# Cross-attention pipeline: fixed PSUM homes for three slots, and another order of the cycle

### What does this kernel compute?

```python
def _L0_xattn_ref(x, context, Wq, Wk, Wv, Wo, bo):   # x normalised (1,512,512), context (1,8192,384)
    q = x @ Wq                                       # 16 heads of 64
    k = context @ Wk
    v = context @ Wv
    ...
    sim = jnp.einsum('bhid,bhjd->bhij', q, k) * SCALE
    attn = jax.nn.softmax(sim, axis=-1)
    out = jnp.einsum('bhij,bhjd->bhid', attn, v)
    ...
    return out @ Wo + bo
x = x + _L0_xattn_ref(_layernorm(x, axis=-1), ctx_768, ...)
```

### Which lines change?

Slots keep one home each: SA for scores a and afterwards keys and values, SB for scores b and the row of maxima, MAX for both maxima. The cycle on TensorE becomes maximum 1, scores a, scores b, maximum 2, keys, values, row of maxima, and both weighted sums of the cycle before. Values are projected for the block of the cycle itself. VectorE evicts keys and values in the cycle that made them, behind both reductions. ScalarE converts the keys ahead of the first high part. The cycles of the lead-in take the slots in turn.

```diff
+        SA, SB, MAX = slot
...
-            return 0 <= c + 1 < BLOCKS
+            return 0 <= c < BLOCKS          # has_v
...
                 def cycle(c):
                     p, j = at_pair(c)
+                    unit = 2 * (c + M_AHEAD)
+                    if has_m(c):
+                        pe.wait_ge(k_hi, (unit // 4) * 2 + 2)
+                        pe.wait_ge(m_red, unit)
+                        maxima(unit, MAX)
                     if has_s(c):
                         if j == 0:
                             pe.wait_ge(mr_set, p + 1)
                             pe.wait_ge(q_lo, p + 1)
-                        if has_m(c - 1):
-                            pe.wait_ge(m_red, 2 * (c - 1 + M_AHEAD) + 1)
-                        else:
-                            pe.wait_ge(v_done, c)
+                        if has_k(c - 1):
+                            pe.wait_ge(k_lo, c + K_AHEAD)
+                        if c == 0:
+                            pe.wait_ge(m_red, unit)
+                        pe.wait_ge(v_done, c)
+                        scores(c, 0, SA)
                         if has_r(c - 1):
                             pe.wait_ge(mr_set, p + 2)
-                        scores(c, 0, role(0, c))
-                        if has_m(c - 1):
-                            pe.wait_ge(m_red, 2 * (c - 1 + M_AHEAD) + 2)
-                        else:
-                            pe.wait_ge(exp_done, 2 * c - 1)
-                        scores(c, 1, role(1, c))
+                        pe.wait_ge(exp_done, 2 * c)
+                        scores(c, 1, SB)
                     if has_m(c):
-                        pe.wait_ge(k_lo, min(c + K_AHEAD, BLOCKS))
-                        pe.wait_ge(v_done, c + 1)
-                        maxima(2 * (c + M_AHEAD), role(2, c))
+                        pe.wait_ge(m_red, unit + 1)
+                        maxima(unit + 1, MAX)
+                    if has_v(c):
                         pe.wait_ge(exp_done, 2 * c + 1)
-                        maxima(2 * (c + M_AHEAD) + 1, role(0, c))
-                    if c >= 2:
-                        weigh(2 * c - 3)
-                    if j != 1 and 1 <= c <= BLOCKS:
+                        if has_k(c):
+                            project_keys(c + K_AHEAD, SA[:, 0])
+                        project_values(c, SA[:, 1])
+                    if has_r(c):
+                        pe.wait_ge(exp_done, 2 * c + 2)
+                        max_row(p + 1, SB)
+                    if 1 <= c <= BLOCKS:
                         weigh(2 * c - 2)
-                    if has_r(c):
-                        if has_m(c):
-                            pe.wait_ge(m_red, 2 * (c + M_AHEAD) + 1)
-                        else:
-                            pe.wait_ge(v_done, c + 1)
-                        max_row(p + 1, role(2, c))
-                    if has_k(c) or has_v(c):
-                        pe.wait_ge(exp_done, 2 * c + 2)
-                    if has_k(c):
-                        project_keys(c + K_AHEAD, role(1, c)[:, 0])
-                    if has_v(c):
-                        project_values(c + 1, role(1, c)[:, 1])
-                    if j == 1 and c <= BLOCKS:
-                        weigh(2 * c - 2)
+                        weigh(2 * c - 1)
...
                 def cycle(c):                # ScalarE
-                    exp(2 * c, role(0, c))
-                    exp(2 * c + 1, role(1, c))
+                    exp(2 * c, SA)
+                    exp(2 * c + 1, SB)
+                    if has_k(c):
+                        keys_high(c + K_AHEAD, SA[:, 0])
                     probabilities_high(2 * c)
-                    if has_k(c):
-                        keys_high(c + K_AHEAD, role(1, c)[:, 0])
                     probabilities_high(2 * c + 1)
                     weights_high(c)
...
                 def cycle(c):                # VectorE
                     p, j = at_pair(c)
-                    if c >= 1 and has_k(c - 1):
-                        keys_low(c - 1 + K_AHEAD, role(1, c - 1)[:, 0])
-                    if has_v(c - 1):
-                        values(c, role(1, c - 1)[:, 1])
                     if has_m(c):
-                        reduce_maxima(2 * (c + M_AHEAD), role(2, c))
+                        reduce_maxima(2 * (c + M_AHEAD), MAX)
                     if has_o(c):
                         normalise(p - 1)
                     if has_m(c):
-                        reduce_maxima(2 * (c + M_AHEAD) + 1, role(0, c))
-                    row_and_weights(c)
+                        reduce_maxima(2 * (c + M_AHEAD) + 1, MAX)
+                    if has_k(c):
+                        keys_low(c + K_AHEAD, SA[:, 0])
+                    if has_v(c):
+                        values(c, SA[:, 1])
+                    row_and_weights(c, SB)
```

More of the change, by code:

```diff
@@ L185, in cross_attention, with early_slot @@
         Q_AFTER = {1: 0, 3: 1, 6: 2, 9: 3, 12: 4, 15: 5, 18: 6, 21: 7}
-        def role(i, c):
-            return slot[(i - c) % S_SLOTS]
+        SA, SB, MAX = slot
+        def early_slot(unit):
+            return slot[unit % S_SLOTS]
         def has_k(c):
@@ L394, in early_cycle @@
                                 pe.wait_ge(m_red, unit - 2)
-                            if c == -1 and n == 1:
+                            if has_r(c - 1):
                                 pe.wait_ge(mr_set, 1)
-                            maxima(unit, role(2 + n, c))
+                            maxima(unit, early_slot(unit))
                     if has_r(c):
-                        pe.wait_ge(m_red, 2 * (c + M_AHEAD) + 1)
-                        max_row(0, role(2, c))
+                        pe.wait_ge(m_red, 2 * (c + M_AHEAD))
+                        max_row(0, early_slot(2 * (c + M_AHEAD) + 2))
                     g = c + K_AHEAD
@@ L410, in early_cycle @@
                         project_queries(Q_AFTER[g], O[:, early_bank(g, 1)])
-                    if has_v(c):
-                        pe.wait_ge(m_red, 2 * (c + M_AHEAD))
-                        project_values(c + 1, role(1, c)[:, 1])
                 def turn_queries():
@@ L464, in cycle @@
-                    if has_v(c):
-                        project_values(c + 1, role(1, c)[:, 1])
-                    if j == 1 and c <= BLOCKS:
-                        weigh(2 * c - 2)
+                        if has_k(c):
[5 more added lines that the diff above has]
+                    if 1 <= c <= BLOCKS:
+                        weigh(2 * c - 2)
+                        weigh(2 * c - 1)
@@ L636, in early_cycle @@
                         for n in range(2):
-                            reduce_maxima(2 * (c + M_AHEAD) + n, role(2 + n, c))
+                            reduce_maxima(2 * (c + M_AHEAD) + n, early_slot(2 * (c + M_AHEAD) + n))
                     keys_low(g, O[:, early_bank(g, 0)])
@@ L644, in early_cycle, with row_and_weights @@
                         queries_low(Q_AFTER[g], O[:, early_bank(g, 1)])
-                    row_and_weights(c)
-                def row_and_weights(c):
+                    row_and_weights(c, early_slot(2 * (c + M_AHEAD) + 2))
+                def row_and_weights(c, W):
                     p, j = at_pair(c)
@@ L651, in row_and_weights @@
                     if has_r(c):
-                        set_rows(p + 1, role(2, c))
+                        set_rows(p + 1, W)
                     weights_low(c)
```

### What does the profiler show before the change?

How to read it: one execution, slowest core, us unless ns; L and a number is a source line. 1 busy time by engine, 2 the same in 40 slices (tenths; PEclk the granted TensorE clock), 3 DMA queues, 4 the chain that set the end, 5 groups by cost and what they waited for, 6 DMA issues and landing times. The chain is left out here.

```text
span 2084.3 us, 59712 instructions
## 1 busy us (share of the span) xinstructions
PE 1938.7 (93%) x26364; PEld 1291.2 (62%) x26364; DVE 1202.6 (58%) x1758; ACT 1312.4 (63%) x1603; POOL 1172.1 (56%) x576
## 2 busy tenths in 40 slices
PE   6879999999999999999999999999999987768998
PEld 3446666766766676667666766776677753454444
DVE  5885656656655665566566666665531126576453
ACT  5647666666676666666667666666788825564442
POOL 4426667666676666666666766766789940120000
PEclk9999999999999999999999999999999999788999
DMA  6300000000000000000000000000003100004310
GB/s 213 106 5 2 6 6 2 2 6 6 3 2 6 6 2 6 6 2 3 6 6 2 2 6 2 2 2 2 2 23 103 39 2 18 4 2 142 121 60 21
DMA packets 32172, 49.83 MB, mean 24 GB/s; under 512 B 2728, under 2 KB 18216, under 8 KB 31920
## 3 DMA queue, kind: packets, MB, share of 16 engines
q1 hardware_dynamic: 31920, 46.06, 6.9%
HBM read 43.96 MB, written 1.05 MB: 22 GB/s over the span
## 5 line engine op out<-in xcount | busy, mean ns | idle before, releaser
L294 POOL TENSOR_TENSOR pl<-p,ph 128x1024 f16<-128x1024 f32 x512 | 1089.2, 2131 | 476.1 <-ACT ph L534 476.1
L600 DVE TENSOR_REDUCE cmx<-slot 128x2 f32<-128x1024 f32 x512 | 603.7, 1221 | 251.9 <-PE slot L337 251.9
L527 ACT ACTIVATE p<-slot 128x1024 f32<-128x1024 f32 x512 | 496.4, 1021 | 167.3 <-PE slot L353 167.3
L534 ACT ACTIVATE ph<-p 128x1024 f16<-128x1024 f32 x512 | 535.5, 1054 | 0.0
L377 PEld LDWEIGHTS pv<-vt,ph 128*128 128x128 f16 x4096 | 378.5, 97 | 71.3 <-issue 52.5
L377 PE MATMUL pv<-vt,ph 128*128 128x65 f16 x4096 | 413.6, 195 | 3.0 <-POOL pl L294 3.0
L379 PE MATMUL pv<-vt,ph 128*128 128x64 f16 x4096 | 412.0, 196 | 0.0
L381 PE MATMUL pv<-vt,pl 128*128 128x65 f16 x4096 | 410.6, 194 | 0.0
L381 PEld LDWEIGHTS pv<-vt,pl 128*128 128x128 f16 x4096 | 383.2, 100 | 0.0
L379 PEld LDWEIGHTS pv<-vt,ph 128*128 128x128 f16 x4096 | 382.6, 98 | 0.0
L326 PE MATMUL slot<-w_hl,store 128*128 128x128 f16 x4608 | 299.6, 219 | 0.3 <-ACT p L527 0.3
(11 more groups left out here) (180 smaller groups left out, 1723.9 us busy)
## 6 DMA issues: line engine op xcount, KB each, us to landing
store<-in_ctxT SPq DMA_DIRECT2D x32, 384.0 KB, 3.8
store<-in_L_ffn_w_in SPq DMA_DIRECT2D x8, 1024.0 KB, 7.5
store<-in_L_ffn_w_out SPq DMA_DIRECT2D x8, 1024.0 KB, 5.5
store<-in_L_xattn_Wo SPq DMA_DIRECT2D x1, 2048.0 KB, 9.0
w_raw<-in_wk_pairs SPq DMA_DIRECT2D x8, 192.0 KB, 2.4
w_raw<-in_wv_pairs SPq DMA_DIRECT2D x8, 192.0 KB, 2.3
p<-in_x SPq DMA_DIRECT2D x1, 1024.0 KB, 5.5
k_high<-in_L_xattn_Wq SPq DMA_DIRECT2D x1, 1024.0 KB, 9.0
```

Source lines behind the costliest of these rows:

```text
L294: nc.gpsimd.tensor_tensor(PL[:, k % P_RING], p32[:, k % P32_RING], ph[:, k % P_RING], ALU.subtract).then_inc(pl_ready, 1)
L527: nc.scalar.activation(p32[:, k % P32_RING], W[:].rearrange("p h n -> p (h n)"), ACT.Exp, scale=EXP_SCALE).then_inc(exp_done, 1)
L534: nc.scalar.activation(ph[:, k % P_RING], p32[:, k % P32_RING], ACT.Copy).then_inc(ph_ready, 1)
L600: nc.vector.tensor_reduce(cmx[:, p % 2, :, 2 * (b % 2) + unit % 2, b // 2], W[:], X_AXIS, ALU.max).then_inc(m_red, 1)
```

### How long did it take before?

| what | value |
|---|---|
| time, median of 3 runs | 2087.42 us (2082.76 to 2087.95) |
| profiled execution: its own time, its span | 2086.07 us, 2084.3 us |
| busy TensorE (matmuls) | 1938.7 us, 93% |
| busy ScalarE, VectorE, GpSimd | 1312.4, 1202.6, 1172.1 us |
| stretch 340 to 1460 us, TensorE busy | 1086.37 of 1120.00 us, clock 0.99 |
| stretch 1580 to 1700 us (no keys or maxima), TensorE busy | 114.26 of 120.00 us, clock 0.97 |
| exponentials start to start, steady cycle | 6.04 us |
| exponentials start to start, cycle without keys and maxima | 4.41 us |

### Faster or slower?

Change in run time: -2.1%.

The changed kernel took 2039.33 us (median of 4 runs, 2037.58 to 2043.83) against 2085.66 us for the kernel before: ratio 0.9786, 95% interval 0.9774 to 0.9798. That is 46 us less by the medians and 42 to 47 us by the interval, outside the predicted range.

A forecast was written before the change was run, and what follows sets the result against it. TensorE was taken to set the steady cycle of 6.04 us. The terms summed as 2087.4 - 20 (splits) - 3 (maximum rows) + 13 (drain) = 2077 us; the prediction was 2078 us, range 2060 to 2096.

The forecast's parts named there:

- regular cycle: Steady cycle on TensorE: same wait for the first exponential, same cover and following work, so 6.04 us again, 0 for some 218 cycles.
- weight splits: VectorE queue, thirteen times: keys and values evicted first, split delays only maximum 1's reduction; 1.5 us saved each, 20 in all.
- row of maxima: TensorE, seven times: the maximum rows no longer stand ahead of scores a; 3 us saved.
- remaining stall: TensorE at maximum 2, whose wait for maximum 1's reduction the split prolongs after the change: about 1.7 us estimated.
- part of the slow matmuls: TensorE behind the new split stall: some slow matmuls remain, making 2.3 us lost per split together with the stall.
- the old loss: Kernel before, per split: TensorE still for 2.42 us, then maximum to next scores 5.72 against 4.30 us; together about 3.8 us.
- Drain: Cycles without maxima: values wait for the first exponential, about 0.38 us idle in each of 35 cycles of 4.41 us; 13 us added.

### Why was the prediction wrong?

It forecast 2078 us, 9 us less; the kernel took 2039 us. The direction was right. The step that failed outright put the regular cycle at no change; the saving on the weight splits was sized too small, and that of the row of maxima had the wrong sign.

The main cause of the gain is the place of the weight splits in VectorE's queue. In the kernel before, each of 13 splits (VectorE's low part of a later pair's weights) stood ahead of the eviction of keys and values out of PSUM, for which TensorE waited: 43 us lost in all by the lengths of the cycles. Behind the evictions they lose 9 us. With the splits left out the kernel before fell from 2083 to 2042 us and the changed one only from 2039 to 2030 us, and the changed kernel with the split put back ahead of the evictions took 2074 us. In the kernel before, the old place was dear because GpSimd held the split there: with GpSimd's subtraction cut to 64 of its 1024 columns and the place unchanged, the splits lost 10 us and the kernel took 2051 us.

- **Splits, forecast 20 us saved, 34 found.** The mechanism was right (evictions first, then only maximum 2 waits), the size of the remaining stall was not: forecast 1.7 us, measured 0.66. With part of the slow matmuls the prediction had 2.3 us lost per split; the traces show 0.72. First, it carried over the split's 2.17 us, but these were mostly waiting: the split ends 0.41 us after GpSimd's running subtraction, and with that subtraction cut to 64 columns it took 0.56 us. In the changed kernel less of the subtraction is still to run when the split starts, and it takes 1.23 us. The Trainium skill, "SBUF — State Buffer", section "Who interferes with whom", says that a VectorE instruction with two inputs in SBUF contends with a GpSimd instruction that reads SBUF; the 0.56 us against 2.17 us agree. Second, a stall of 0.66 us left the granted clock at 1.00, where after the old 2.42 us it was 0.61 over one stretch of 3.4 us. Another error went the other way: the old loss was put at 3.8 us for every split, from one that had met the low clock, and is 3.3 us on average (five of 2.39, eight of 3.90).
- **Regular cycle, forecast unchanged at 6.04 us, 5.94 found, 23 us in all.** This step failed. It was right that the wait for the first exponential is equally long and covered by the same matmuls. It took what follows the wait as equal too, and missed the 0.10 us that TensorE loses between matmuls on 64 and on 128 rows. Two such changes fall in each cycle; in the new order one of them lies inside the wait. In the kernel before, with two waits moved away from that gap, the gap stayed, so they are not its cause. In the changed kernel, with maximum 2 moved between keys and values, so that two more changes are open, the cycle grew to 6.37 us, by the 0.215 us of the matmuls and 0.2 us for the changes. The Trainium skill, "TensorEngine Tiling (Array Packing)", section "Key Properties", says "Mode switching requires drain"; the gaps of this trace agree.
- **Drain, forecast 13 us added, 11 found.** Right in mechanism and size: values wait for the exponential of the slot that they take; the cycle went from 4.41 to 4.74 us.
- **Row of maxima, forecast 3 us saved, 2 us added.** There was no wait to save: the 0.64 us over the regular cycle are the row's own matmuls and the changes of shape around them, in both kernels. New are 0.32 us in the cycle ahead, where VectorE's scaling of the maxima, held by GpSimd to 1.45 us, delays the reduction for which maximum 2 waits.

With the measured sizes in the same sum, 2087.4 - 34 - 23 + 11 + 2, it comes to about 2043 us; the 2087.4 us are the median of three runs of the kernel before, which with a fourth is 2085.66 us.

### What carries over to other kernels?

Put rare work of an in-order engine behind the steps for which the bottleneck engine waits, and look at what that rare work itself waits for: a long duration of a small instruction can be another engine's. Where matmuls of different shapes alternate, put the changes between them into waits that exist anyway. When an order of groups changes, add up the gaps between the groups too, since equal work and an equal wait do not make an equal cycle.

### What did the runs show of the hardware?

- A VectorE split of 128 x 384 from two SBUF inputs took 2.17, 1.23 or 0.56 us, depending on how much of a GpSimd subtraction was still to run; in the changed kernel GpSimd's next subtraction grew from 2.13 to 2.44 us. A VectorE scaling of 128 x 8 took 1.45 us beside a subtraction and 0.17 us without one.
- A change between matmuls on 64 rows and on 128 rows left a gap of about 0.10 us in either direction when no wait covered it, and so did a change from weights of 128 columns to one column and back.
- After a standstill of 2.42 us TensorE went on at full clock at first, and the granted clock was 0.61 a few microseconds later; after 0.66 us it stayed at 1.00. Stalls of about the same length did not always cost it: eight of 13 did in the kernel before, seven of 13 with the split put back, two of 13 in the kernel before with two waits moved.
- Two waits that had long been met lengthened the gap ahead of maximum 2 from 0.53 to 0.60 us when they stood ahead of the wait for the exponential.
